# Attention over 32 x 32 images: moving a transposed slab with one DMA instead of four, and block transposes that read every fourth column

### Which function is being tuned?

```python
def _L0_conv_ref(x, gamma, beta, W_kqv, b_kqv, W_proj, b_proj):   # x: (32, 128, 32, 32) float32
    mean = jnp.mean(x, axis=(0, 2, 3), keepdims=True)
    var = jnp.var(x, axis=(0, 2, 3), keepdims=True)
    t = (x - mean) * jax.lax.rsqrt(var + EPS)
    t = t * gamma[None, :, None, None] + beta[None, :, None, None]
    t = t.reshape(B, C, H * W).transpose(0, 2, 1)
    kqv = t @ W_kqv.T + b_kqv
    q, k, v = jnp.split(kqv, 3, axis=-1)
    s = jnp.einsum('bnc,bmc->bnm', q, k) / scale
    attn = jax.nn.softmax(s, axis=-1)
    o = jnp.einsum('bnm,bmc->bnc', attn, v)
    o = o @ W_proj.T + b_proj
    o = o.transpose(0, 2, 1).reshape(B, C, H, W)
    return o + x
```

### What does the change do?

The source partition `i` and the sub-block `q` of a slab together give the key's partition. Before, sub-block `q` held 32 neighbouring columns of a 128-column tile and went to partitions `32 q` to `32 q + 31`, one DMA for each `q`. Now sub-block `q` holds the columns `4 j + q`, and the single DMA writes source row (`i`, `q`) to partition `4 i + q`. The semaphore then rises by 16 for a slab in place of 64. The order of keys in `pt_raw` is the same as before, and nothing else is changed.

```diff
--- before.py
+++ after.py
@@ -159,7 +159,7 @@
         value_sums_ready = sem("value_sums_ready")
         value_read = sem("value_read")
         out_ready = sem("out_ready")
-        MOVE_COUNT = 16 * BLOCKS
+        MOVE_COUNT = 16
 
         block = ctx.enter_context(nc.Block())
 
@@ -205,10 +205,8 @@
 
                 after(sp, pt_low_ready, (group - 1) * BLOCKS + a + 1 if not isinstance(group, int) or group else 0)
 
-                for q in (0, 2, 1, 3):
-                    sp.dma_start(pt_raw[q * BLOCK:(q + 1) * BLOCK, a, :],
-                                 turned[a * BLOCK:(a + 1) * BLOCK, buf, q].rearrange("p m t i -> p (m t i)"),
-                                 ).then_inc(moved[a], 16)
+                sp.dma_start(pt_raw[:, a, :],
+                             turned[a * BLOCK:(a + 1) * BLOCK, buf].rearrange("p q m t i -> p q (m t i)")).then_inc(moved[a], 16)
 
             def moves(group, buf, reload=None):
                 for a in range(BLOCKS):
@@ -527,7 +525,7 @@
                         after(dve, moved[a], (group - 1) * MOVE_COUNT)
                 dve.wait_ge(exp_ready, tile + 1)
                 nc.vector.transpose(turned[:, buf, :, :, t, :].rearrange("p q m i -> p m q i"),
-                                    probs[:, j % PROBS, :].rearrange("p (m q j) -> p m q j", m=TILES, q=BLOCKS),
+                                    probs[:, j % PROBS, :].rearrange("p (m j q) -> p m q j", m=TILES, q=BLOCKS),
                                     ).then_inc(turned_ready, 1)
                 if t == GROUP - 1:
                     if isinstance(group, int) and group == 0:
```

### What does the profiler show before the change?

One profiled execution on the slowest core, in us unless ns is written; L12 is line 12 of the kernel. 1 busy time (PEld: TensorE's weight loads), 2 busy tenths in 40 slices (PEclk: granted clock), 3 DMA queues, 4 the chain that ended last, 5 costly groups with the idle time before them and its releaser, 6 DMA issues.

```text
span 920.3 us, 14479 instructions
## 1 busy us (share of the span) xinstructions
PE 836.1 (91%) x3789; PEld 670.6 (73%) x3789; DVE 800.9 (87%) x956; ACT 711.9 (77%) x1036; POOL 689.3 (75%) x327
## 2 busy tenths in 40 slices
PE   1067999999999999999999999999999999999986
PEld 1045878878787787777877777788787787877864
DVE  5689989989899989999989999999898999989971
ACT  3568878888788787888888878888888788878761
POOL 0015888878778788887878888888788888887874
PEclk9999999999999999999999999999999999999997
DMA  9907788988889788898888988888887888888784
GB/s 336 405 1 183 183 226 227 220 224 217 215 205 241 217 228 224 216 219 221 209 232 219 222 218 227 218 226 199 235 232 222 223 228 207 227 207 223 200 219 127
DMA packets 106685, 200.77 MB, mean 218 GB/s; under 512 B 28848, under 2 KB 62128, under 8 KB 106672
## 3 DMA queue, kind: packets, MB, share of 16 engines
q1 hardware_dynamic: 62400, 182.52, 72.3%
q10 hardware_dynamic: 44272, 18.10, 9.8%
HBM read 48.50 MB, written 17.83 MB: 72 GB/s over the span
## 4 chain that ended last, share of the span: by engine, by line
DVE 32%; PE 19%; DMA 17%; issue 13%; SPq 13%; ACT 3%; DVEq 1%; POOL 1%; ACTq 0%; POOLq 0%
DMA pt_raw<-turned 13%; DVE turned L529 13%; SPq L209 13%; DVE neg_max L518 11%; PE value_sums L679 8%; DMA turned<-in_x 4%; PE scores L655 3%; DVE value_sums L547 3%; PE scores L657 3%; PE scores L656 3%; DVE y_low L508 2%; DVE v_low L513 2%; ACT probs L420 1%; PE projected L640 1%; PE projected L633 1%
## 5 line engine op out<-in xcount | busy, mean ns | idle before, releaser
L287 POOL TENSOR_TENSOR pt_low<-pt_raw,pt_high 128x1024 fp32r<-128x1024 f32 x256 | 613.3, 2406 | 157.6 <-ACT pt_high L399 112.4
L420 ACT ACTIVATE probs<-scores,neg_max 128x1024 f32<-128x1024 f32 x256 | 285.8, 1116 | 149.3 <-DVE neg_max L518 148.6
L529 DVE STREAM_TRANSPOSE turned<-probs 128x1024 f32<-128x1024 f32 x256 | 314.9, 1230 | 59.3 <-DMA pt_raw<-turned 59.1
L518 DVE TENSOR_REDUCE neg_max<-scores 128x1 f32<-128x1024 f32 x256 | 306.7, 1198 | 2.5 <-PE scores L657 1.5
L399 ACT CAST pt_high<-pt_raw 128x1024 fp32r<-128x1024 f32 x256 | 266.3, 1041 | 16.9 <-DMA pt_raw<-turned 16.8
L655 PE MATMUL scores<-u_high,y_high 128*128 128x512 f32 x512 | 210.6, 411 | 13.6 <-DVE y_low L508 7.6
L657 PE MATMUL scores<-u_high,y_low 128*128 128x512 f32 x512 | 200.6, 392 | 0.0
L656 PE MATMUL scores<-u_low,y_high 128*128 128x512 f32 x512 | 200.1, 391 | 0.0
L679 PE MATMUL value_sums<-pt_high,v_high 128*128 128x512 f32 x512 | 140.0, 397 | 8.2 <-ACT pt_high L399 8.2
L679 PE MATMUL value_sums<-pt_high,v_low 128*128 128x512 f32 x512 | 137.5, 392 | 0.0
L679 PE MATMUL value_sums<-pt_low,v_high 128*128 128x512 f32 x512 | 136.6, 390 | 0.0
(11 more groups left out here) (68 smaller groups left out, 531.0 us busy)
## 6 DMA issues: line engine op xcount, KB each, us to landing
pt_raw<-turned SPq DMA_DIRECT2D x1024, 128.0 KB, 2.8
x_in<-in_x SPq DMA_DIRECT2D x32, 512.0 KB, 4.2
inv_rows<-inverses ACTq DMA_DIRECT2D x64, 256.0 KB, 5.3
out_dram<-x_in SPq DMA_DIRECT2D x32, 512.0 KB, 5.2
turned<-in_x SPq DMA_DIRECT2D x28, 512.0 KB, 7.6
inverses<-inv_blocks ACTq DMA_DIRECT2D x64, 16.0 KB, 2.3
w_in<-in_w_kqv ACTq DMA_DIRECT2D x1, 192.0 KB, 4.1
wp_in<-in_w_proj ACTq DMA_DIRECT2D x1, 64.0 KB, 5.8
```

The lines of the kernel that those rows point to most:

```text
L287: nc.gpsimd.tensor_tensor(slab(pt_low[:, buf, a]), pt_raw[:, a, :], slab(pt_high[:, buf, a]).bitcast(F32), ALU.subtract).then_inc(pt_low_r ...
L420: nc.scalar.activation(probs[:, j % PROBS, :], scores[j % 2][:, :], ACT.Exp, bias=neg_max[:, s:s + 1], scale=1.0, accum_out=row_sum[:, s:s ...
L518: nc.vector.tensor_reduce(neg_max[:, j % SMALL:j % SMALL + 1], scores[j % 2][:, :], axis=AX.X, op=ALU.max, negate=True).then_inc(max_ready, 1)
L529: nc.vector.transpose(turned[:, buf, :, :, t, :].rearrange("p q m i -> p m q i"), probs[:, j % PROBS, :].rearrange("p (m q j) -> p m q j", ...
```

### What were the times without the change?

| | before |
|---|---|
| time, median of 3 runs | 923.41 us (917.07 to 924.74) |
| profiled execution, its own time / its span | 922.13 us / 920.3 us |
| PE busy | 836.1 us (91%) |
| PEld busy | 670.6 us (73%) |
| DVE busy | 800.9 us (87%) |
| ACT busy | 711.9 us (77%) |
| POOL busy | 689.3 us (75%) |
| queue q1 (loads, stores, moves) | 62400 packets, 182.52 MB, 72.3% of 16 engines |
| chain that ended last, by engine | DVE 32%; PE 19%; DMA 17%; issue 13%; SPq 13%; ACT 3% |

### Did it help?

The kernel now needs 15.8% more time.

The changed kernel takes 1,066.5 us (median of 6 runs) beside 920.5 us for the kernel before on the same chip: a ratio of 1.158, 95% interval 1.154 to 1.161. It is slower by about 146 us. The profiled execution spans 1,064.1 us.

A forecast was written before the change was run, and what follows sets the result against it. The prediction took VectorE to bound the kernel, with TensorE idle between tiles: 801 us busy now, 273 us for longer transposes and about 40 us of remaining idle time give about 1,115 us, range 900 to 1,200.

The forecast's parts named there:

- VectorE has no room for longer transposes: In the loop, VectorE is busy 546 us from 200 to 800 us, so longer transposes lengthen the kernel.
- The price of the read: In all 256 transposes, reading one word in four costs 1.07 us more each, 273 us in all.
- The sum: Over the whole kernel: VectorE's 801 us, 273 added and about 40 us of remaining idle time, about 1,115 us.
- the case in which the read is free: Strided transposes stay at 1.23 us, buffer waits vanish, kernel ends at 908 us; faster by over 1% was given 0.32.
- The guess that an isolated word costs twice its neighbour's time: In the transposes' strided read, an isolated word occupies the read twice as long as a neighbouring one; 1.07 us more each.
- an estimated 0.7 us more per transpose and 1,025 us: Alternative for the transposes from the skill's 1.73 ns per column where one source hops at every element; no row showed it.
- the single DMA by itself would bring the kernel to 908 us: In the moves, 768 of 1,024 issues go and 59 us of VectorE waits vanish; gain about 15 us.
- the landing: For the slab's single DMA, the forecast cited a 512 KB load that lands in 4.2 us.
- the floor: In the loop of some 840 us, TensorE at 98% busy allows at most 2% gain, about 15 us.
- the waits on the moves go: In the loop, the 59 us in which VectorE waits for moves out of turned go with the single DMA.

### Why was the prediction right, and which of its steps were not?

**The main cause.** The forecast was 1,115 us, from longer transposes on a VectorE that is nearly full; the kernel took 1,066.5. All 256 block transposes of VectorE now read one 4-byte word of every 16 bytes, and each takes 2,038 ns in place of 1,230. With this read alone, and the four small DMAs kept, the kernel took 1,059.9 us (1.147 of before, 1.143 to 1.151), beside 1,066.5 us for the whole change; with the read put back alone and the single DMA kept it took 955.1 us. Of the 146 us the read by itself makes 136.

**That VectorE has no room for longer transposes: right.** It was busy 546 of 600 us of the loop before, with 42 more spent waiting for moves, and is busy 590 after. VectorE's busy time rose by 200.0 us (800.9 to 1,000.9); its idle time fell by 56.2, nearly the 57.2 by which the waits on the moves fell (59.1 to 1.9), and the span grew by the difference, 143.8 us. TensorE went from 902 matmuls per 200 us to 773.

**The price of the read: right in kind, mis-sized, and argued from a false mechanism.** The forecast took 1.07 us more per transpose; it was 0.81 (2,038 less 1,230), so 207 us in 256 transposes and not 273. VectorE's busy time rose by a little less, 200.0 us, as the records of successive instructions overlap, by 57.6 us in all before and by 68.0 after. The sum also let idle time beside the waits on the moves fall from 60 to 40 us; it stayed at 61.3, and 63.2 with the 1.9 of waits that are left. With the measured 200.0 and 63.2 in the sum, 800.9 + 200.0 + 63.2 is the span of 1,064.1 us. No instruction of the kernel before had such a read, so that it would cost anything was a guess, and the direction was in part luck; the range of 900 to 1,200 us also held the 908 us of the case in which the read is free. The guess that an isolated word costs twice its neighbour's time fell: with the transposes reading every second column, 8 bytes apart, a transpose took 1,231 ns and the kernel 924.8 us (1.001 of before, 0.999 to 1.003). With pairs of words at steps of 16 bytes it was 1,231 ns again. Of the reads tried, only one word out of each 16 bytes costs. The Trainium skill, "SBUF — State Buffer", "Door 1: The DMA port swizzle (why [64,N] ≈ [32,N])", notes lines of 16 bytes with two hits per line needed for the full rate; the three durations here, 1,231, 1,231 and 2,038 ns, agree. The same note counts a stride of 4 fp32 as free; here a step of four words cost 808 ns per transpose, so for that the measurement decides otherwise. By the Trainium skill, "Vector Engine (DVE) Microarchitecture Reference", in the paragraph on the SBUF access granule under "Measured stream behaviour on trn2", full rate needs runs of two adjacent words; here every second word ran at full rate, so for this transpose the measurement decides otherwise. The price of that section's table for one source that hops at every element, 1.73 ns per column, had given an estimated 0.7 us more per transpose and 1,025 us (800.9, 0.7 for each of 256 transposes and 40 add up to about 1,020); measured were 0.81 us and 1,066.5 us, between that estimate and the forecast.

**That the single DMA by itself would bring the kernel to 908 us: wrong twice.** Its issues were counted (768 fewer), but the landing was taken from a 512 KB load that spreads over 128 partitions, 4.2 us. The slab's DMA reads its 512 KB out of 32 partitions, 16 KB from each, and landed after 8.2 to 8.5 us. With the single DMA and the old transposes the DMA engines were busy 96% of the loop, VectorE waited 72.2 us for moves in place of 59.1, and the kernel took 955.1 us, 1.035 of before (1.031 to 1.039). When the DMA of the same size read 4 KB from each of 128 partitions (the blocks then land where the products do not need them; bytes, issues and waits are the same), it landed after 3.1 us and the kernel took 890.8 us. So a DMA of 512 KB is not slow in itself; what undoes the saved issues is how its source lies on the partitions. The Trainium skill, "SBUF — State Buffer", in the section named above, puts partitions 0 to 31 on 8 of 16 ports and 0 to 127 on all 16; the fall of q1's packet time from 811 to 467 us between the two sources agrees in direction. But the four small DMAs of the kernel before also read 32 partitions each, and their packets took 665 us, not 811. Why they fare better than the one large DMA stays open: it was not tried, and they differ from it in size, in the rows that they take from a partition (one, not four) and in the partitions that they write (32, not 128).

The second error is the floor. TensorE "98% busy" was read as at most 2% to gain, 908 us. With free moves the kernel reached 890.8 us, 3.5% below. The busy share counted overlapping matmul records and covered gaps: one after the other, the matmuls of the scores started every 0.23 us while the record of each lasted 0.39, so a gap under about 0.16 us did not show. Three of them in the kernel before:

```profile
471.20 0.39 PE L656 MATMUL scores<-u_low,y_high 128*128 128x512 f32 x1
471.43 0.39 PE L657 MATMUL scores<-u_high,y_low 128*128 128x512 f32 x1
471.65 0.39 PE L655 MATMUL scores<-u_high,y_high 128*128 128x512 f32 x1
```

Before, 902 matmuls fell in a window of 200 us, and with free moves 933, at one granted clock of 1.00.

**That the waits on the moves go: right, for another reason.** They fell from 59.1 to 1.9 us, but with the strided read and the four old DMAs they were gone too (0.0), and with the single DMA and the old read they grew to 72.2. So the longer transposes removed them, as they spread the groups apart, and not the DMA.

**Why the slow DMA hardly shows in the result.** In the changed kernel a group takes longer in VectorE, and the moves fit beside it. The whole change spans 1,064.1 us and the strided read alone 1,059.6, with VectorE equally busy (1,000.9 and 1,000.8 us). The 4.5 us are spread over several of VectorE's waits: those for the moves are 1.9 us and not 0.0, those for the inverses of the row sums, a DMA that lands after 7.3 us and not 5.2, are 15.3 us against 10.7, and those for TensorE's products with the values are shorter, 8.4 us against 11.8.

### What carries over to other kernels?

Before you let a strided view save DMAs, count the words that a compute engine reads of each 16 bytes: here two were free and one cost 66% more time in every transpose (2,038 against 1,230 ns). Judge a DMA by the packet time of its queue and by how its source lies on the partitions, not by its bytes or its number of issues: one DMA of 512 KB, four rows out of each of 32 partitions, landed in 8.2 us, and one row out of each of 128 in 3.1. And where an engine stands at 98% busy, do not call the rest a floor before you have compared the instructions that it completes per window with those of a run in which nothing holds it up: here 902 and 933.

### What did the hardware show beside this?

After the change TensorE waits more, and at least once falls to its lower clock for a time that a mean over the window hides. Two views of the kernel after: TensorE's instructions, and a window of 2.3 us (PE, PEld, DVE, ACT, POOL busy, granted clock, DMA share, GB/s).

```profile
435.02 1.07 PE L677 MATMUL value_sums<-pt_high,v_low 128*128 128x512 f32 x4
437.95 0.49 PE L631 MATMUL projected<-u_high,a_high 128*128 128x512 f32 x1 [1.85 <-DVE v_low L511]
438.27 0.39 PE L632 MATMUL projected<-u_low,a_high 128*128 128x512 f32 x1
...
439.14 0.63 PE L654 MATMUL scores<-u_low,y_high 128*128 128x512 f32 x1
```

```profile
438.90:441.20 2.30, 2.30 (x7) 1.79 (x6) 2.30 (x4) 2.23 (x4) 1.46 (x2) 0.50 0.95 143
```

TensorE stood idle for 1.85 us before 437.95. About 1 us after it resumed, its matmuls took 0.63 us in place of 0.39, at a granted clock of 0.50: the level of 1.2 GHz in place of 2.4. In the middle window of the loop the mean is 0.97. No run isolates what this costs; VectorE, not TensorE, sets the pace there.
